# Twelve units of attention beside the scan, and two between the projections of the gating stage

**Trace summary.** How to read it: one execution, slowest core, us unless ns; L and a number is a source line. 1 busy time by engine, 2 the same in 40 slices (tenths; PEclk the granted TensorE clock), 3 DMA queues, 4 the chain that set the end, 5 groups by cost and what they waited for, 6 DMA issues and landing times. The chain is left out here.

```text
span 7547.4 us, 75077 instructions
## 1 busy us (share of the span) xinstructions
PE 5206.2 (69%) x24604; PEld 1726.8 (23%) x24604; DVE 5228.6 (69%) x6448; ACT 4165.9 (55%) x4708; POOL 2808.3 (37%) x2160
## 2 busy tenths in 40 slices
PE   7000005565898769775888769775888769789997
PEld 3000002321222213321222113321222113323332
DVE  6798988965888778765888778666888778700001
ACT  4333311135898725246888725246888625267774
POOL 0688930004788700004888600005788600000000
PEclk8555557677999888777999888777999888799998
DMA  2688761326988833436988832427888833411112
GB/s 100 189 205 211 192 171 28 101 104 174 225 205 209 223 104 77 125 106 183 222 207 208 224 106 66 136 101 187 218 209 207 209 105 77 125 42 34 32 33 73
DMA packets 382131, 1085.71 MB, mean 144 GB/s; under 512 B 122349, under 2 KB 149433, under 8 KB 362393
## 3 DMA queue, kind: packets, MB, share of 16 engines
q1 hardware_dynamic: 294128, 717.67, 32.6%
q0 software_dynamic: 55296, 302.01, 19.9%
q10 hardware_dynamic: 32296, 61.05, 2.7%
HBM read 574.14 MB, written 204.47 MB: 103 GB/s over the span
## 5 line engine op out<-in xcount | busy, mean ns | idle before, releaser
L923 DVE TENSOR_TENSOR_SCAN mix_ps_h<-mix_ps_h,mix_carry,mix_dbu 128x512 f32<-128x512 f32 x1536 | 1970.8, 1283 | 573.0 <-POOL mix_dbu L872 236.6
L674 ACT ACTIVATE mix_p<-mix_ps_s,keep_temp 128x1024 f32<-128x1024 f32 x1760 | 2110.3, 1201 | 354.3 <-PE mix_ps_o L646 176.9
L872 POOL TENSOR_TENSOR mix_dbu<-mix_du,mix_bc 128x512 f32<-128x512 f32 x1536 | 2072.1, 1604 | 327.7 <-DMA mix_bc<-scratch_bc 171.2
L632 PE MATMUL mix_ps_s<-mix_q,mix_k 64*128 64x512 f16 x10560 | 1398.8, 387 | 512.7 <-DMA mix_v<-scratch_v 273.7
L646 PE MATMUL mix_ps_o<-mix_p,mix_v 128*64 128x512 f32 x7040 | 1742.8, 617 | 0.1
L838 ACT ACTIVATE mix_ps_h<-mix_delta,keep_a 128x512 f32<-128x512 f32 x1536 | 1064.0, 693 | 689.2 <-DVE mix_hc L942 681.0
L942 DVE TENSOR_TENSOR mix_hc<-mix_ps_h,mix_bc 128x512 f32<-128x512 f32 x1536 | 1034.9, 674 | 0.0
L1044 PE MATMUL l0post_ps_ps<-l0post_acc,keep_w_out 128*96 128x512 f32 x384 | 194.1, 645 | 1059.1 <-DVE l0post_acc L1093 1059.1
L1446 DVE SCALAR_TENSOR_TENSOR l1pre_qkv<-l1pre_pad,keep_dw,l1pre_qkv 96x2048 f32<-96x2048 f32 x384 | 880.6, 2339 | 3.7
L632 PEld LDWEIGHTS mix_ps_s<-mix_q,mix_k 64*128 64x128 f16 x10560 | 408.0, 95 | 1787.3 <-ACT mix_p L674 642.5
L616 POOL MEMSET mix_v<- 128x960 f32 x4 | 3.6, 898 | 2118.4 <-POOLq L59 2118.4
(11 more groups left out here) (163 smaller groups left out, 4538.3 us busy)
## 6 DMA issues: line engine op xcount, KB each, us to landing
mix_y<-mix_hc POOLq DMA_DIRECT2D x384, 768.0 KB, 10.1
mix_bc<-scratch_bc SPq DMA_DIRECT2D x512, 512.0 KB, 7.1
mix_k<-scratch_k SPq DMA_DIRECT2D x96, 384.0 KB, 12.5
scratch_u<-l0pre_u_conv SPq DMA_DIRECT2D x12, 2048.0 KB, 6.3
scratch_z<-l0pre_z_silu ACTq DMA_DIRECT2D x12, 2048.0 KB, 6.3
mix_delta<-scratch_delta SPq DMA_DIRECT2D x48, 512.0 KB, 12.4
mix_du<-scratch_u SPq DMA_DIRECT2D x48, 512.0 KB, 13.8
scratch_y<-mix_y SPq DMA_DIRECT2D x32, 768.0 KB, 19.9
```

The costliest lines, as they stand in the source:

```text
L632: mm = pe.matmul(self.s_ps[:, g % self.s_bufs, cols], self.k[rows, n, t * 128:(t + 1) * 128], self.q[rows, qb, n, :], start=(n == 0), stop ...
L674: act.activation(self.p[:, g % 3, :], self.s_ps[:, g % self.s_bufs, :], ACT.Exp, bias=self.keep["temp"][:, 1, h:h + 1], scale=self.keep["t ...
L872: pool.tensor_tensor(dbu[:, q % DBUS, :], du[:, j % 2, m, cols], bc[:, a % BCS, 0, cols], ALU.mult).then_inc(dbu_ready, 1)
L923: dve.tensor_tensor_scan(h[:, q % HBANKS, :], h[:, q % HBANKS, :], dbu[:, q % DBUS, :], carry[:, col:col + 1], ALU.mult, ALU.add).then_inc ...
```

**Timings so far.**

| what | value |
|---|---|
| time, median of 3 runs | 7546.62 us (7543.93 to 7546.97) |
| the profiled execution's own time | 7549.32 us |
| its span in the profile | 7547.4 us |
| busy: TensorE, VectorE, ScalarE, GpSimd | 5206.2, 5228.6, 4165.9, 2808.3 us |
| first pass of the loop, scan stage, 1790 to 2655 us: TensorE, VectorE, ScalarE, GpSimd busy | 725.2, 728.8, 720.4, 694.0 us |
| the same stretch: granted clock, share of the DMA engines | 0.93, 0.85 |
| scan of image 0, no attention beside it, 230 to 1040 us: VectorE, ScalarE, GpSimd busy | 710.1, 277.7, 695.7 us |
| gating stage of the first pass, 2655 to 2855 us: TensorE, VectorE, ScalarE busy | 139.3, 149.7, 56.6 us |
| first exponential in that stage; start and end of the last tile's last matmuls | 2664.4 us; 2818.98 and 2820.0 us |

**Reference program.**

```python
# layer 0, per image; u, z from a projection, delta, Bm, Cm from u
def step(hc, inp):
    d_t, B_t, C_t, u_t_ = inp
    dA = jnp.exp(d_t[..., None] * A)                       # 384 channels x 16 states
    hc = dA * hc + (d_t * u_t_)[..., None] * B_t[:, None, :]
    return (hc, jnp.einsum('bdn,bn->bd', hc, C_t))
y = ys.transpose(1, 0, 2) + u_c * Dskip
y = _snake(y) * _silu(z)
y = y + depthwise_conv3x3(y, le_w)
out = proj_out_w @ (out_proj_w @ y)
x = x + out
# layer 1, per image
qkv = depthwise_conv3x3(w_qkv @ gn(x) + b_qkv, w_dw) + b_dw
q, k = l2norm(q), l2norm(k)                                # over 4096 places
attn = softmax(einsum('bhdn,bhdm->bhnm', q, k) * temperature)
out = w_proj @ einsum('bhnm,bhdm->bhdn', attn, v) + b_proj
x = x + out
```

**Modification.** The scan stage of each pass takes units 0 to 11 in place of 0 to 12, and `layer0_finish` takes units 12 and 13 in place of 13 alone. Its 64 steps are no longer all ahead of the tiles: 30 stand before the first quarter's tiles, 6 before the second's, 14 before the third's and 14 before the fourth's, on TensorE and ScalarE alike. Units 12 to 15 are the fourth head. `share(i, n, total)` and the order of the filter on VectorE are as they were.

```diff
--- before.py
+++ after.py
@@ -992,6 +992,14 @@
         passes += [rest[i:i + 2] for i in range(0, len(rest) - 2, 2)]
         passes += [[(quarter, m, range(c, c + 1)) for quarter, m, _ in rest[-2:]] for c in both]
 
+        def attended(t):
+
+            ahead = min(att.steps, 30)
+            rest = att.steps - ahead
+            cuts = [0, ahead, ahead + rest // 5, ahead + rest * 3 // 5, att.steps]
+            quarter, i = divmod(t, NCB * PER)
+            return range(cuts[quarter], cuts[quarter + 1]) if i == 0 else ()
+
         def filtered(t):
 
             quarter, c = t // (NCB * PER), t % (NCB * PER) // NCB
@@ -1032,10 +1040,11 @@
 
             @block.tensor
             def _(pe):
-                for g in range(att.steps):
-                    att.tensor(pe, g)
-                pe.wait_ge(x_in, 16)
                 for t in range(NT):
+                    for g in attended(t):
+                        att.tensor(pe, g)
+                    if t == 0:
+                        pe.wait_ge(x_in, 16)
                     quarter, mo, xcols, cols = place(t)
                     pe.wait_ge(conv, filtered(t))
                     if t >= 3:
@@ -1049,11 +1058,11 @@
 
             @block.scalar
             def _(act):
-                for g in range(att.steps):
-                    att.scalar(act, g)
-                    if (i := att.finished(g)) is not None:
-                        att.read_by_scalar(act, i)
                 for t in range(NT):
+                    for g in attended(t):
+                        att.scalar(act, g)
+                        if (i := att.finished(g)) is not None:
+                            att.read_by_scalar(act, i)
                     _, mo, cols, _ = place(t)
                     act.wait_ge(tile_done, t + 1)
                     act.activation(x[:, mo, cols], ps[0:CB, t % 3, :], ACT.Copy).then_inc(x1_ready, 1)
@@ -1621,8 +1630,8 @@
         if batches > 1:
             with nc.Fori(1, batches) as b:
                 layer0_project(nc, io, keep, dram, b)
-                scan_and_attend(nc, keep, dram, b - 1, True, everything[:-3])
-                between(b, everything[-3:-2], everything[-2:])
+                scan_and_attend(nc, keep, dram, b - 1, True, everything[:-4])
+                between(b, everything[-4:-2], everything[-2:])
         scan_and_attend(nc, keep, dram, batches - 1, False, everything)
         layer1_finish(nc, io, keep, dram, batches - 1)
 
```

**Forecast.** It took no engine alone to be full in the scan and TensorE to bound the changed gating stage; 16 us gained and 19 us lost a pass, three times, gave plus 9 us: 7556 us, range 7515 to 7590 us.

**Outcome.** About level: a run takes 0.31% more time than it did.

The change made the kernel slower by 0.31%: 7564.05 us, median of 9 runs (7558.85 to 7573.43), against 7543.93 us before in the same comparison (9 runs); the ratio is 1.0031, 95% interval 1.0021 to 1.0041. That is less than the 20.1 us between the medians, because the profiled execution was 5.4 us slower than the median before the change and 1.3 us faster than it after.

The account below looks back on a forecast made before the run.

Parts of the forecast that it names:

- The prediction's balance: Over three passes: gain 16 us in the scan, loss 19 us in gating, plus 9 us in all, 7556 us.
- figure of 1.84 us of VectorE for each recurrence: Scan stage: VectorE recurs 384 times at about 1.84 us, with no engine alone full.
- The gating stage, forecast at 19 us a pass: Gating stage: TensorE's 64 steps and 16 tiles end near 2838 us, not 2820; loss 18 us plus 1 us pipe refill.
- The spreading: Gating stage: the second unit's steps fill TensorE's 31 us of idleness before the third quarter.
- The scan stage, forecast at 16 us a pass: Scan stage: one unit fewer and no load of the fourth head's keys and values, gain 16 us a pass.
- The even share: Scan stage: one of thirteen units costs 3 us of their 37 us; the forecast put the gain above this.
- The way to the other side: Scan stage: ScalarE and TensorE in lockstep, 30 us a pass back, 33 us faster, 7514 us; faster by over 0.2%: 0.28.

**Why the prediction was right, and where its terms were off.**

**The main cause.** The kernel became slower by 20 us (7564.05 against 7543.93 us) because moving one unit of attention out of the scan stage gave back 18.0 us a pass there, and doing it in the gating stage cost 23.3 us a pass. These two make 16 us in three passes; the other 4 us are less than the executions of one kernel differ by (7558.85 to 7573.43 us after the change). The gating stage had been bound by VectorE's filter, for which TensorE stood idle 38 us between its first and its last projection tile, 31 us of it in one piece. The change puts 34 steps of 1.76 us, 60 us, between these tiles. They filled the idle time and lengthened the way from the first tile to the last by 21.5 us (98.4 us before, 119.9 us after), and TensorE became what ends the stage. That loss was shown alone: with 13 units kept beside the scan and the two units in the gating stage, the kernel took 77 us more than before, and its gating stages 22.9 us a pass more. The gain was shown alone too: with the lighter scan and the old gating stage, the kernel took about 40 us less.

**The prediction's balance** was a gain of 16 us and a loss of 19 us a pass, a loss of 9 us in all, at 7556 us. A kernel slower by over 0.2% had the largest chance, 0.40, and 0.31% was measured. The direction and the mechanism of the gating stage held. Both terms were too small, by 2.0 and 4.3 us, so that their errors partly cancelled, and the balance came out at a loss of 5.3 us a pass in place of 3. The two terms do not deserve the same credit: the loss was added up from rows, while the gain of 16 us was chosen between 3 and 37 us without a sum behind it, and that it came within 2 us is in part luck. Its figure of 1.84 us of VectorE for each recurrence enters no sum; 728.8 us for 384 of them are 1.90 us.

**The gating stage, forecast at 19 us a pass, measured 23.3 us.** The forecast summed TensorE's work: 64 steps of 1.76 us, 16 tiles of about 3.5 us and 5 us of waiting for the first filtered quarter. Each of these was right (a tile takes 3.44 us, and the wait was 5.07 us); only their sum from 2663 us on is 2837 us and not 2838. What it left out, in the first pass: after that wait the first tile's six matmuls took 5.13 us in place of 2.81 us, 2.3 us, and the first step of attention started 54.3 us after the last recurrence in place of 52.9 us, 1.4 us. With 33 steps ahead of the first tile in place of 30, wait and slow tile both vanished, the stage was 7.3 us shorter a pass, and the kernel took 7542.65 us, the time of before within 0.1%. So TensorE sets the stage's end in the change: what was taken from its lost time came off the end in full. It does so by a narrow margin, since with 33 steps TensorE already waits 0.75 us for VectorE's filter before the third quarter.

**The spreading.** The forecast took it as given that the tiles of the first quarters go between the steps of the second unit. With all 64 steps ahead of the tiles the stage took 31.5 us a pass more than in the change and the kernel 7653.85 us: VectorE stood 58 us until the first quarter's tiles had released its buffer. The change's loss of 23 us a pass is what remains after its order of work has avoided this.

**The scan stage, forecast at 16 us a pass, measured 18.0 us.** The forecast gave two reasons without dividing the sum: 32 fewer steps for ScalarE and TensorE, which were busy 720 and 725 of 865 us, and the fourth head's keys and values, no longer loaded there. Both count. With 416 steps and four heads loaded, as before, a scan took 828.1 us in the mean of the passes, with only three heads loaded 820.3 us, with 384 steps and four heads 820.2 us, and with both as changed 810.1 us. By the kernels' times, too, either one put back costs the same, 12 us a pass, and both put back 19 us (the kernel with the load put back also has two small copies in the setup stage). But this is a mean over passes that are not alike.

The steps act through ScalarE, which takes exponentials and decays in a fixed order: VectorE's waits for decays fell from 46.1 to 21.8 us in the first pass and were back at 47.3 us with the 32 steps put back. With the number of steps the proportion of decays to steps changes as well (384 decays beside 384 steps in place of 416), and no run here separates this from the work that was taken away.

The load acts by way of its landing. TensorE comes to the new head and waits for the values, ScalarE waits behind it, and the scan behind ScalarE. With the fourth head loaded beside 384 steps these waits were 20.0, 19.9 and 18.7 us in the pass where the values took 27.3 us to land. In the kernel before they took 14.9 and 16.2 us to land in the first two passes, and TensorE waited 4.9 and 6.2 us; in the third they took 27.4 us, TensorE waited 17.5 us, and that scan was 14 us longer than the other two. With 416 steps and only three heads loaded the first two scans were as long as before (821.9 and 823.5 us against 823.7 and 823.1) and the third 22 us shorter. So beside 416 steps nearly all of what the load cost was one late landing in one pass of three. What delays it stays open.

**The even share was rightly rejected.** All 13 units together lengthen the first pass's scan by only 37 us over one without attention, 3 us each, but the last one with its load was worth 18 us in the mean, and its 32 steps alone 8 to 10. That the first units fill idle time, and the last one meets engines that have little left, fits this; no kernel with fewer units was run to show it.

**The way to the other side** that the forecast named, 30 us a pass given back in the scan, (33 us faster, 7514 us, which is 1 us outside the stated range) did not come: 18.0 us in the mean, 26.6 us in the third pass at most, and there because of the late landing in that pass of before.

**What to carry to other kernels.**

Work that fills the idle time of a stage is cheap until the engine that does it has more to do than the stage is long; then every microsecond counts in full. So add up that engine's work, its unavoidable waits included, before moving the next piece, and compare it with all of its idle time: here 60 us of attention went between the tiles where 38 us had been idle, and the stage grew by 23 us a pass. When the work of one engine is interleaved by hand, put as much of it ahead of the first wait as the wait is long (three steps more were worth 21 us of the kernel), but not ahead of work that releases another engine's buffers (thirty-four more cost 90 us). When a term differs between the passes of a loop, look at each pass before explaining the mean: in the kernel before, the cost of the fourth head's load was nearly all in the one pass in which it landed late. The gain of taking work out of a stage is not its average cost there; it depends on how much idle time the last piece and its loads still find there.

**What the runs showed of the hardware.**

A short wait of TensorE can cost more than its length. After 5.07 us of idleness the first tile's six matmuls took 5.13 us, without the wait 2.81 us; the single instructions of that tile took 784 to 1137 ns, and in the kernel with 33 steps ahead the tiles' instructions range from 590 to 670 ns. The granted clock is 0.52 over the slow tile, which is the 1.2 GHz level, and 1.00 over the next one. In the kernel before, TensorE's wait of 4.28 us in the same stage was followed by a tile of 5.15 us at a granted clock of 0.53, but its wait of 2.72 us by one of 2.81 us at 1.00.

Over 2700 to 2750 us the granted clock is 0.93 with the wait and 1.00 without (busy times of TensorE, its weight loads, VectorE, ScalarE and GpSimd; the last three columns are granted clock, DMA share and GB/s; the slow tile of the change, the longer stretch of the change, then the same with 33 steps ahead):

```profile
2707.50:2712.50 5.00, 4.96 (x6) 1.79 (x7) 4.89 (x5) 0.00 (x0) 0.00 (x0) 0.52 0.00 0
```
```profile
2700.00:2750.00 50.00, 44.81 (x148) 14.30 (x144) 43.79 (x42) 15.29 (x18) 0.00 (x0) 0.93 0.02 4
```
```profile
2700.00:2750.00 50.00, 49.88 (x190) 15.39 (x188) 45.97 (x42) 20.30 (x21) 0.00 (x0) 1.00 0.02 5
```

The Trainium skill, on its page "TensorE: Matmul & The Clock Gate" in the part on the HAM clock gate, says that the slow clock of 1.2 GHz is the default and that activity releases the full 2.4 GHz. The durations here agree, with 590 ns at the full clock and 1137 ns at most just after the wait.

The time that one and the same load takes to land can nearly double from pass to pass. The fourth head's values, 768 KB, landed after 14.9, 16.2 and 27.4 us in the three passes before the change, and 15.4, 18.4 and 26.8 us when only the gating stage was changed; no run here shows why the third pass is the late one.
